# Perceiver kernel: where the key and value projections stand in the first cross attention

### Which function is being tuned?

```python
def _L0_xattn_ref(q, k, v, mask, wq, bq, wk, bk, wv, bv, wo, bo):
    qh = _split_heads(q @ wq + bq)
    kh = _split_heads(k @ wk + bk)
    vh = _split_heads(v @ wv + bv)
    logits = jnp.einsum('bhqd,bhkd->bhqk', qh, kh) * inv_sqrt_dk
    logits = logits + mask * -1000000000.0
    attn = jax.nn.softmax(logits, axis=-1)
    out = jnp.einsum('bhqk,bhkd->bhqd', attn, vh)
    ...
    return out @ wo + bo

x = x + _L0_xattn_ref(_layernorm(x, axis=-1), ctx_1024, ctx_1024, mask_1x1xSxS2_fk1, ...)
```

### Which lines change?

The two values steps of batch 0 no longer stand ahead of the first quad. They come behind quads 1 and 4 of batch 0. The two keys steps of batch 1, which stood behind quads 3 and 7 of batch 0, come behind quads 7 and 10. The steps themselves, the DMAs and the rest of the list (`projections` for b of 0 and above) are the same.

```diff
     def projections(b, j):
 
+        if b < 0:
+            return {1: ("values", 0, 0), 4: ("values", 0, 1), 7: ("keys", 1, 0), 10: ("keys", 1, 1)}.get(j)
         if j == 3 or j == 7:
             return ("keys", b + 2, j // 4) if b + 2 < B else None
         if b >= 0 and (j == 11 or j == 15):
             return ("values", b + 1, j // 4 - 2) if b + 1 < B else None
         return None
 
-    order = [("queries", 0, 0), ("queries", 0, 1), ("keys", 0, 0), ("keys", 0, 1), ("values", 0, 0), ("values", 0, 1)]
+    order = [("queries", 0, 0), ("queries", 0, 1), ("keys", 0, 0), ("keys", 0, 1)]
     for i in range(AHEAD):
         order.append(("quad", i // SLOTS, i % SLOTS))
         if i < SLOTS and projections(-1, i):
```

### Where does the old version spend its time?

One profiled execution on the slowest core, in us unless ns is written; L12 is line 12 of the kernel. 1 busy time (PEld: TensorE's weight loads), 2 busy tenths in 40 slices (PEclk: granted clock), 3 DMA queues, 4 the chain that ended last, 5 costly groups with the idle time before them and its releaser, 6 DMA issues. The chain is left out here.

```text
span 2232.2 us, 28373 instructions
## 1 busy us (share of the span) xinstructions
PE 1891.0 (85%) x11709; PEld 981.2 (44%) x11710; DVE 1119.5 (50%) x1343; ACT 916.8 (41%) x1208; POOL 73.8 (3%) x84
## 2 busy tenths in 40 slices
PE   6999997562993888999999999999999998984734
PEld 3344444342662322255444444444544444652522
DVE  4755661233112233455554655554755447874467
ACT  2144446121220211165554455553555535652424
POOL 5000000002002000000000000000000000000000
PEclk9899999685996999999999999999999999996856
DMA  5303221104241100000000000000000000000010
GB/s 160 95 10 98 83 86 59 64 13 152 83 159 50 67 19 19 19 10 20 19 10 20 10 11 19 20 10 20 10 10 20 10 10 1 1 1 14 1 38 19
DMA packets 41889, 86.04 MB, mean 39 GB/s; under 512 B 7144, under 2 KB 26219, under 8 KB 40348
## 3 DMA queue, kind: packets, MB, share of 16 engines
q1 hardware_dynamic: 38780, 64.26, 9.4%
q0 software_dynamic: 2976, 19.93, 2.5%
HBM read 66.74 MB, written 12.06 MB: 35 GB/s over the span
## 5 line engine op out<-in xcount | busy, mean ns | idle before, releaser
L1918 DVE TENSOR_TENSOR a_acc<-a_acc,a_slot 128x1024 f32<-128x1024 f32 x216 | 261.5, 1221 | 351.5 <-ACT a_slot L1833 351.4
L1856 DVE TENSOR_REDUCE a_best_c<-a_duo 128x2 f32<-128x1024 f32 x256 | 301.0, 1220 | 185.0 <-PE a_duo L1688 185.0
L1688 PE MATMUL a_duo<-a_keys,a_query 64*128 64x512 f32 x1024 | 245.1, 598 | 32.0 <-ACT a_value L1795 21.7
L1698 PE MATMUL a_duo<-a_query,a_keys 64*128 64x256 f32 x2048 | 256.0, 389 | 6.1 <-DVE a_duo L1909 5.2
L1842 ACT ACTIVATE a_duo<-a_shift 128x1024 f32<-128x1024 f32 x202 | 207.9, 1029 | 126.2 <-DVE a_best_c L1856 118.1
L1833 ACT ACTIVATE a_slot<-a_duo 128x1024 f32<-128x1024 f32 x224 | 217.1, 1021 | 71.2 <-PE a_duo L1698 71.2
L1660 PE MATMUL a_duo<-a_ctxT,a_wk 128*64 128x512 f32 x1024 | 242.0, 596 | 1.1 <-PEq L1502 1.1
L1665 PE MATMUL a_duo<-a_wv,a_ctxT 128*64 128x512 f32 x1024 | 240.4, 592 | 0.0
L1698 PEld LDWEIGHTS a_duo<-a_query,a_keys 64*128 64x128 f32 x2048 | 187.2, 186 | 109.2 <-issue 83.5
L1712 PE MATMUL a_out<-a_slot,a_value 128*64 128x256 f32 x1792 | 218.7, 386 | 5.3 <-ACT a_slot L1833 5.3
L1450 DVE TENSOR_REDUCE b_best<-b_duo 128x2 f32<-128x1024 f32 x128 | 151.1, 1220 | 123.4 <-PE b_duo L1277 123.2
(11 more groups left out here) (343 smaller groups left out, 1645.8 us busy)
## 6 DMA issues: line engine op xcount, KB each, us to landing
a_ctxT<-ctx_t_in SPq DMA_DIRECT2D x32, 512.0 KB, 3.2
b_lead<-ctx_in POOLq DMA_DIRECT2D x8, 1536.0 KB, 7.0
e_win<-L_ffn_W_in_in SPq DMA_DIRECT2D x8, 1024.0 KB, 6.1
b_ctxT<-ctx_t_in SPq DMA_DIRECT2D x8, 512.0 KB, 6.0
b_kp<-b_ku SPq DMA_DIRECT2D x64, 64.0 KB, 2.5
e_wout<-L_ffn_W_out_in SPq DMA_DIRECT2D x8, 512.0 KB, 6.9
b_lead<-mask_1x1xSxS_fk_in POOLq DMA_DIRECT2D x2, 1536.0 KB, 7.4
inputs<-r_zero SPq DMA_DIRECT2D x1, 2560.0 KB, 7.5
```

Of the source, the lines that this page charges most:

```text
L1688: mm = pe.matmul(item_duo(t, q)[:, o * CH:(o + 1) * CH], query[rows, g, b * S + q * P:b * S + (q + 1) * P], keys[rows, g, ch * CH:(ch + 1) ...
L1698: mm = pe.matmul(set_duo(turn(b, k), at)[:, o * 512 + i * S:o * 512 + (i + 1) * S], keys[rows, g, k * P:(k + 1) * P], query[rows, g, b * S ...
L1856: dve.tensor_reduce(best_c[:, ch, first + q:first + q + 5:4], item_duo(t, q)[:].rearrange("p (o n) -> p o n", o=2), AX.X, ALU.max).then_in ...
L1918: dve.tensor_tensor(acc[:, at, :], acc[:, at, :], probabilities(b, k, at), ALU.add).then_inc(summed, 1)
```

### What were the times without the change?

| what | value |
|---|---|
| median of 3 runs (lowest, highest) | 2238.13 us (2234.62, 2239.72) |
| profiled execution, its span | 2233.89 us, 2232.2 us |
| PE busy in the span | 1891.0 us, 85% |
| DVE busy | 1119.5 us, 50% |
| ACT busy | 916.8 us, 41% |
| mean granted TensorE clock | 0.924 |

### Faster or slower?

The edit hardly moved the run time (+0.43%).

The changed kernel took 2247.49 us (median of 8 runs, 2242.81 to 2250.69) against 2238.49 us for the kernel before in the same runs: a ratio of 1.0043, 95% interval 1.0028 to 1.0058. It is slower by about 9 us. The profiled execution took 2246.40 us, its span is 2244.8 us.

What follows compares the result with a forecast made beforehand. VectorE was taken to set the pace in the quads. Its waits at projections, 7.44 us before, would grow by 5.2 to 7.4 us, less 0.5 us at the front: plus 6, so 2244 us, range 2239 to 2250.

Steps and rivals of the forecast that it cites:

- The sum: Whole kernel: added waits of 5.2 to 7.4 us, less 0.5 us gained at the front, expected as plus 6 us.
- The values steps hid behind the keys' DMAs: Ahead of the first quad: values steps end at 44.91, the needed keys' DMAs land at about 45 us.
- The front, from the keys to the first reduction, would give back 0.5 us: Ahead of the first quad: without the values steps the quads start at most some 0.5 us sooner.
- Each added step costs 2.6 us at full clock: Between quads of batch 0: each added projection makes VectorE wait about 2.6 us at full clock.
- One or two of four steps at half clock, 4.8 us each: Between quads: one or two of four projections meet half clock at 4.8 us, making waits 12.6 to 14.9 us.
- The idle wait as the reason for half clock: Ahead of the first quad: TensorE idle from 38 to 45, so clock probably at half for the first values step.
- Everything behind hangs on the fold: After the quads: all later work waits for the fold of batch 0's maxima, so the delay reaches the end.

### Why was the prediction right on the direction and short on the size?

- **The main cause of the 9 us.** The change takes two values steps from a place where they cost nothing and puts them between quads, where VectorE sets the pace and waits at each. VectorE's waits at projections rose from 7.44 us (two) to 16.25 us (four), plus 8.81 us; the first reduction came 0.87 us later after the first keys; 0.18 us lies in the rest. That is 9.86 us more in that stretch of one traced execution, and the medians differ by 9.00 us (interval 6.3 to 13.0 us from the ratio 1.0028 to 1.0058). With the values steps moved alone the kernel took 2243.32 us against 2239.16, a ratio of 1.0022 (1.0011 to 1.0033); with the keys steps moved alone it was not slower, at 2236.20 us.
- **The sum was short, and the range covered it.** Its terms, 5.2 to 7.4 us of added waits less 0.5 us at the front, come to 4.7 to 6.9 us, and 9.00 us was measured. Both terms missed to the same side; 2247.49 us lies within the forecast range of 2239 to 2250 us because that range was wider than the sum.
- **The values steps hid behind the keys' DMAs: right.** Without them the first quad waited 6.91 us for those DMAs and began 10.30 us after the first keys' eviction, against 10.39 us before. With the values steps left out altogether, the kernel took 2239.30 us against 2239.16 with them in the order of before.
- **The front, from the keys to the first reduction, would give back 0.5 us: wrong in sign.** The first quad began only 0.09 us sooner, and it ran at half clock, so that its first reduction came 2.12 us behind its start (47.52 to 49.64) instead of 1.16 us (45.00 to 46.16). The front lost 0.87 us.
- **Each added step costs 2.6 us at full clock: right.** Where the step and the quads ahead of it met full clock the wait was 2.60 to 2.72 us, in the kernels without extra matmuls. With the values steps left out, one keys step ran at full clock (3.70 us) behind quads at half clock, and there it was 3.13 us. Two steps of 2.6 us are 5.2 us of the 8.81 us of added waits.
- **One or two of four steps at half clock, 4.8 us each: right in number, too small in price.** Both values steps met half clock, at 5.17 and 5.88 us; the forecast was 12.6 to 14.9 us of waits, and they were 16.25. The price of 4.84 us had been read from a keys step in which the clock rose again, and which held the next quad off for 5.02 us; the two values steps did so for 5.34 and 6.21 us. Against full clock the two paid 5.85 us more, where the kernel before paid 2.24 us more in one keys step: a net 3.6 us through the clock. This split rests on the traced executions, one of each kernel. It is also why the two moves do not add up: with the keys steps moved alone no step met half clock, with the values steps moved alone one did (4.89 us), and with both moved two did.
- **The idle wait as the reason for half clock: too narrow.** TensorE's idle 6.91 us did bring the clock to 0.50 ahead of the first values step. But the clock was back at 1.00 from 57 to 63 us and fell again in the quads, ahead of the second values step, so that two steps at half clock came out as forecast partly by luck. And with matmuls run in the idle wait the first step met full clock (wait 2.62 us), the clock fell in the following quads instead (0.50 from 57 to 63 us), the waits still summed to 15.11 us, and the kernel took 2246.82 us. So the clock can fall in the quads without any idle wait ahead of them; with an extra matmul in each half of a quad it stayed at 1.00 from 45 to 123 us. The Trainium skill, "TensorE: Matmul & The Clock Gate", Part 1: The HAM clock gate, says that activity releases the throttle. The changed kernel agrees: in its first values step the clock rose from 0.50 (51 to 54 us) to 1.00 (from 57 us).
- **Everything behind hangs on the fold: borne out, within some 2.5 us.** From the fold to the end there are 2142.07 us before and 2142.20 us after, but the traced executions differ by up to 7.5 us in that rest, so this pair alone shows little. The medians show more: against before, the stretch up to the fold changed by 9.86 us and the median by 9.00 in the changed kernel, by 6.66 and 4.16 with the values steps moved alone, by -2.30 and -2.96 with the keys steps moved alone, and by 8.03 and 7.66 with the wait filled.
- **What stays open.** Why the clock falls in one row of quads and not in another: in the kernel before it fell after some 5 us of quads, at 50 us, and then stayed at 1.00 through quads from 71 to 90 us. That TensorE does too little in the quads to keep it is supported by the extra matmuls, and not settled by them. Nor is it known how often each step meets half clock over many executions.

### What carries over to other kernels?

A wait that holds work is free room; before that work is moved, look at what else ends at the end of the wait (here DMAs that need the same 7 us). A projection between steps that another engine paces costs the time until the next step can start, plus the refill (1.17 us here, from the next quad's start to its first reduction), less the work that the paced engine still has. In the changed kernel a keys step at full clock cost 3.63 and 1.17 less 2.20, which is 2.60 us; the second values step, at half clock, cost 6.21 and 1.17 less 1.50, which is 5.88 us. So a full buffer or two does not hide a step of 3.7 us. Where the clock can fall, price a step at half clock too: the same values step took 3.72 or 6.28 us by its place among the quads.

### What did the runs show of the hardware that was not expected?

The two halves of a quad use different rows of TensorE's array and run in it together, and a matmul over all rows between them ends that. Behind a projection at full clock the 8 records of both halves take 1.14 us together, as the timeline of the changed kernel shows:

```profile
80.51 1.14 PE L1279 MATMUL b_duo<-b_kp,b_qp 32*128 32x512 f32 x8
```

With one matmul of 128x512 over all rows ahead of each half, each half and each such matmul took a slot of its own of 1.06 us (starts at 70.27, 71.33 and 72.39 us), so that a half came every 2.11 us and VectorE, which had paced these quads at 1.14 us (8 in 9.16 us), waited 0.89 us at each. The 32 extra matmuls made the kernel 32.6 us slower (2271.86 against 2239.27 us), though in a keys step four of them take 3.70 us, 0.92 us each (the profile shows each as two records, x8; the 8 or 16 matmuls of a keys or values step are counted in such records). The same overlap shows at half clock: with the values steps left out, the first half took 2.11 us from its start to its reduction (45.30 to 47.41 us) at a clock of 0.50, yet 8 reductions followed in 9.17 us, one in 1.15 us. The Trainium skill, "TensorEngine Tiling (Array Packing)", Tiling Modes, Key Properties, says that different tiles work in parallel and that a change of the tiling mode drains TensorE. The 1.14 us for both halves together agree with the first; the separate slots of 1.06 us fit the second, though no run here takes the change of mode apart from the lost overlap.
